# Post-norm RWKV block: both projection halves at the step's head, square sums in the projections' banks, gates ahead of the up projection

## The chip, the cores and the metric

The kernel runs on one core of a Trainium2 chip. The metric is the device time of one execution in microseconds (us). A core has TensorE (matmuls, written PE in the profile; PEld are its weight loads), VectorE (DVE), ScalarE (ACT), GpSimd (POOL) and SyncE (SP), which issues the transfers. Each runs its own instructions in order; they meet at semaphores. Matmuls write PSUM, which has 8 banks of 128 partitions x 512 f32; VectorE and ScalarE read it.

## What is computed

```python
# x: (8, 2048, 256) f32
shifted = x moved by one token;  k_in, v_in, r_in = x*mix + shifted*(1-mix)
k, v, r = k_in @ Wk, v_in @ Wv, sigmoid(r_in @ Wr)      # 256x256
rwkv = scan over tokens (running maximum, numerator, denominator) of k, v
x = layernorm(x + (r * rwkv) @ Wo)
h = layernorm(x) * g1 + b1n
h = gelu(h @ ternary(w1).T + b1)                        # 256 -> 1024
h = layernorm(h) * g2 + b2n                             # over the 1024
x = layernorm(x + h @ ternary(w2).T + b2)               # 1024 -> 256
```

## The kernel before

The 8 sequences are cut into 32 tiles of 512 tokens (`NT` = 32, `TOK` = 512), four to a sequence. The 256 channels are two halves of 128 partitions (`KC` = 2). The tiles go through a software pipeline that is written out by hand: in step i, every engine works on tile i (projections and token scan), i-1 (attention output, residual, first norm), i-2 (second norm's rows, up projection), i-3 (down projection) and i-4 (last norm, store). Steps 0 to 4 and 29 to 35 are unrolled, 5 to 28 run in a loop of four steps a pass. Each engine's `step(i, j)` fixes the order of its work; `here(i)` is true where tile i exists, `at(i, n)` only in step n.

PSUM holds `kvr_ps` (three banks: k, v, r, each for one half of 128 channels x 512 tokens), `up_ps` (three banks, used in turn by the eight chunks of the up projection) and `row_ps` (two banks, for the down projection's four token columns and the attention output).

TensorE in one step: `kvr(i, 0)`, the three projections of the first channel half; `down(i-3, 0, 2)`, two of four token columns; `square_rows(i-3)`, sums over partitions of the squared gelu outputs, into bank `SQ_BANK` = 2 of `up_ps`; `kvr(i, 1)`; `sums(i-3)`, which turns these sums into a column, in the same bank; `down(i-3, 2, 4)`; `turn_h(i-2)`, transposes of the normed rows into banks 0 and 1 of `up_ps`; `att(i-1)`; `up(i-2)`, eight chunks of four matmuls (a bf16 and an f16 part of the hidden state for each of two input halves). Chunk f waits for the gelu of chunk f-3, which frees its bank.

VectorE: `wkv_a(i, h)` scans k of one half for the running maximum and makes `dlt` from it, which also frees the k bank; `z_part` (second residual and statistics of tile i-4) and `stream` (the residual stream of tile i-2) between the halves; `mix(i+1)`, the mixed inputs of the next tile; `density` (scan of the denominator), `steps_of_v`, `gate_arg`, `low_h` (the f16 part of the hidden state), `residual(i-1)`, and `wkv_c`, the scan of the values and the gated output `rwkv`.

ScalarE: `squares(i-3)` in two parts, `values(i, h)` (copies v out of its bank and takes Tanh of r), `copy_down` (down columns to `proj`), `z_end(i-4)` (last norm), `copy_rows` and `copy_sums` (between the two steps of the square sums), `weights(i)` (two Relus on both halves of `dlt`, one Exp), `ln_den`, `high_h` (the bf16 part of the hidden state), `gates(i)`, `gelus(i-2)`. Exp and Ln need one table, Tanh and Gelu another: two loads a step.

GpSimd: `diffs(i+1)` (token differences for the mix), then the row factors of the norms: `rs_ln3(i-4)`, `rs_ln2(i-3)` (needs `proj` and the square sums), `rs_ln1(i-1)`, and `norm_h(i-1)`, the normed rows that `turn_h` transposes in the next step. SyncE loads the columns of x three tiles ahead, the rows two ahead, and stores the result.

In step 2 alone VectorE also makes the constants that the feed-forward part needs (`row_constants`, `bias_consts`), and TensorE the matmuls for them.

Of the kernel before, what the change touches and what calls it, by code (L numbers as in the profile page):

```python
# [40 lines left out]
P = 128  # L41
# [4 lines left out]
SQ_BANK = 2  # L46
# [5 lines left out]
def build(nc, x_in, x_by_channel, Wk, Wv, Wr, Wo, time_decay, time_first, mix_k, mix_v, mix_r,  # L52
# [13 lines left out]
    with ExitStack() as ctx:  # L66
# [199 lines left out]
        def _(pe):  # L266
            def kvr(i, h):
                n = KC * i + h
                to_k, to_v, to_r = (0, dlt_done, k_ready), (1, v_done, v_ready), (2, tr_done, r_ready)
                for w, used, ready in (to_k, to_v, to_r):  # L270
                    if h == 0:
                        pe.wait_ge(mix_done, 6 * i + 2 * (w + 1))
                    if later(n):
                        pe.wait_ge(used, n)
# [26 lines left out]
            def square_rows(i):  # L301
                pe.wait_ge(usq_done, 2 * (i + 1))
                for f in range(FC):
                    g = f % 4 * 32
                    m = pe.matmul(up_ps[g:g + 32, SQ_BANK, :], ones[:, 0:32], usq[:, f, :],  # L305
                                  start=(f < 4), stop=(f >= 4), tile_position=(0, g))
                m.then_inc(sq_ready, 1)

            def sums(i):
                pe.wait_ge(sq_copied, i + 1)  # L310
                for q in range(Q):
                    m = pe.matmul(up_ps[:, SQ_BANK, q:q + 1], sqrow[:, q * P:(q + 1) * P], ones[:, 0:1],
# [3 lines left out]
            def up(i):  # L316
                for f in range(FC):
                    if f >= UP:
                        pe.wait_ge(u_done, FC * i + f - UP + 1)
                    if f == SQ_BANK and at(i, 0):  # L320
                        pe.wait_ge(b1_done, 1)
                    if f == SQ_BANK and here(i - 1):
                        pe.wait_ge(sums_done, i)
# [9 lines left out]
            def down(i, q0, q1):  # L333
                for q in range(q0, q1):
                    t = slice(q * P, (q + 1) * P)
                    if q == 0:
                        pe.wait_ge(u_done, FC * (i + 1))
# [6 lines left out]
                    for f in range(FC):  # L344
                        m = pe.matmul(row_ps[:, q % 2, 0:H + 1], u[:, f, t], w2c[:, f, :],  # L345
# [31 lines left out]
            def step(i, j):  # L377
                if here(i):
                    kvr(i, 0)
                if here(i - 3):  # L380
# [4 lines left out]
                    square_rows(i - 3)  # L385
                if here(i):
                    kvr(i, 1)
                if at(i, 0):
                    weight_sums()
                if here(i - 3):  # L390
                    sums(i - 3)
                    down(i - 3, 2, Q)
                if here(i - 2):
                    if at(i, 2):
                        pe.wait_ge(s_ident, 1)
                    turn_h(i - 2)
                if here(i - 1):
# [7 lines left out]
                if here(i - 2):  # L405
                    up(i - 2)
# [5 lines left out]
        def _(act):  # L412
# [9 lines left out]
            def weights(i):  # L422
                act.wait_ge(dlt_done, KC * (i + 1))
                if later(i):
                    act.wait_ge(rwkv_done, i)
                act.activation(e1, dlt[:], ACT.Relu).then_inc(relu_done, 1)  # L426
                act.activation(e2, dlt[:], ACT.Relu, scale=-1.0).then_inc(relu_done, 1)  # L427
                act.wait_ge(relu_done, 2 * (i + 1))
# [13 lines left out]
            def copy_rows(i):  # L442
# [3 lines left out]
                act.activation(sqrow[:], up_ps[:, SQ_BANK, :], ACT.Copy).then_inc(sq_copied, 1)  # L446

            def copy_sums(i):
# [3 lines left out]
                act.activation(sq_tok[:], up_ps[:, SQ_BANK, 0:Q], ACT.Copy, scale=1.0 / 32).then_inc(sums_done, 1)  # L452

            def gelus(i):
                if later(i):
                    act.wait_ge(down_ready, Q * i)
                for f in range(FC):
# [3 lines left out]
            def gates(i):  # L461
# [4 lines left out]
                               bias=0.5, scale=0.5).then_inc(persist_done, 1)  # L466
                for h in range(KC):
# [40 lines left out]
            def step(i, j):  # L508
                if here(i - 3):
                    squares(i - 3, 0)  # L510
                    squares(i - 3, 1)
# [4 lines left out]
                if here(i - 3):  # L516
                    copy_down(i - 3, 0)
                if here(i - 4):
                    z_end(i - 4)
                if here(i - 3):  # L520
                    copy_down(i - 3, 1)
                    copy_rows(i - 3)
                if here(i):
                    values(i, j, 1)
                if here(i):
                    act.preload_act_table_set("natural_log_exp_and_others")  # L526
                    weights(i)
                if here(i - 3):
                    copy_sums(i - 3)
# [367 lines left out]
```

## Time and profile before

| | us |
|---|---|
| median of 3 runs | 1370.65 (1370.15 to 1370.86) |
| the profiled execution | 1372.81 |
| its span, first to last instruction | 1371.0 |
| TensorE busy in the span | 1255.5 (92%) |
| VectorE busy | 952.4 (69%) |
| ScalarE busy | 880.7 (64%) |
| GpSimd busy | 475.6 (35%) |
| mean granted clock of TensorE | 0.977 of full speed |

A timeline row gives the start in us from the span's start, the length, the engine, the line of the kernel, the operation with output and inputs, and how many like instructions it holds; in brackets the engine's idle time before it, and what ended it. Matmuls overlap and their ends are modelled, so the distance between starts is the better measure of their pace.

### The profile page before, as it was taken

Reading aid. Unit: us, or ns where it says so; the run is one execution under the profiler, and the core shown is the slowest. Engines: PE = TensorE matmul, PEld = TensorE weight load, DVE = VectorE, ACT = ScalarE, POOL = GpSimd, SP = SyncE. Lnnn points to the kernel's source line nnn. Section 1 sums busy time; section 2 is a strip of 40 time slices with the busy share of each in tenths; the row PEclk is TensorE's granted clock in tenths of the full one; section 3 lists DMA queues with packets and bytes.
Section 4 is the critical chain, followed back from the end, with each engine's and each line's share of the span. In section 5 each row is a group of like instructions: output and inputs, shape, how many; then the busy total and the mean of one; then the engine's idle time right before and its main releaser. Section 6 shows DMA issues by size and latency. Waiting matters only on the chain.

```text
span 1371.0 us, 17286 instructions
## 1 busy us (share of the span) xinstructions
PE 1255.5 (92%) x5442; PEld 805.5 (59%) x5442; DVE 952.4 (69%) x1627; ACT 880.7 (64%) x1175; POOL 475.6 (35%) x693
## 2 busy tenths in 40 slices
PE   5458999999999999999999999999999999999995
PEld 2234656665565666556566655656665565666653
DVE  6784777767787766778776677877667787765530
ACT  3463776666677666667766666776666677666553
POOL 3034432234443323444322344432234443222431
PEclk9678999999999999999999999999999999999998
DMA  7001011111101111110111111011111100000000
GB/s 249 0 1 62 10 38 48 46 47 47 44 7 42 46 46 46 46 44 3 44 46 46 46 46 41 6 45 46 46 46 46 40 6 30 32 16 16 17 16 31
DMA packets 47025, 54.06 MB, mean 39 GB/s; under 512 B 3601, under 2 KB 38545, under 8 KB 46993
## 3 DMA queue, kind: packets, MB, share of 16 engines
q1 hardware_dynamic: 46992, 53.66, 12.8%
q8 instruction: 17, 0.28, 0.1%
q14 instruction: 16, 0.12, 0.0%
HBM read 36.88 MB, written 16.78 MB: 39 GB/s over the span
## 4 chain that ended last, share of the span: by engine, by line
PE 57%; ACT 25%; issue 9%; DVE 6%; ACTq 0%; POOL 0%; POOLq 0%; DVEq 0%
PE kvr_ps L276 23%; PE row_ps L345 18%; PE up_ps L327 6%; PE up_ps L329 5%; ACT e L429 4%; PE up_ps L305 4%; DVE hist L570 3%; ACT L526 3%; ACT dlt L468 3%; ACT L540 3%; ACT hT_hi L436 2%; ACT e L426 2%; ACT hist L463 2%; ACT e L427 2%; ACT u L459 1%
## 5 line engine op out<-in xcount | busy, mean ns | idle before, releaser
L345 PE MATMUL row_ps<-w2c,u 128*128 128x257 f32 x2048 | 460.3, 382 | 4.6 <-ACT u L459 2.3
L345 PEld LDWEIGHTS row_ps<-w2c,u 128*128 128x128 f32 x2048 | 386.1, 190 | 74.8 <-issue 16.5
L276 PE MATMUL kvr_ps<-mixed,wkvr 128*128 128x512 f32 x768 | 350.8, 607 | 45.7 <-DVE dlt L564 35.9
L276 PEld LDWEIGHTS kvr_ps<-mixed,wkvr 128*128 128x128 f32 x768 | 146.1, 194 | 234.1 <-issue 182.3
L327 PE MATMUL up_ps<-hT_hi,w_tern 128*128 128x512 bf16 x512 | 195.7, 382 | 43.4 <-ACT u L459 42.1
L561 DVE TENSOR_TENSOR_SCAN hist<-td,hist,kvr_ps 128x512 f32<-128x512 f32 x64 | 82.0, 1282 | 214.4 <-PE kvr_ps L276 214.2
L808 POOL TENSOR_SCALAR rs<-proj 128x4 f32<-128x4 f32 x32 | 25.5, 798 | 590.5 <-ACT proj L475 590.5
L329 PE MATMUL up_ps<-hT_lo,w_tern 128*128 128x512 f16 x512 | 195.3, 381 | 0.0
L459 ACT ACTIVATE u<-up_ps,b1f 128x512 f32<-128x512 f32 x256 | 168.3, 682 | 33.9 <-PE up_ps L329 33.7
L570 DVE TENSOR_TENSOR_SCAN hist<-e,hist 128x512 f32<-128x512 f32 x64 | 78.7, 1271 | 107.3 <-ACT e L429 107.3
L620 DVE SCALAR_TENSOR_TENSOR mixed<-diff,tcol,xT 128x512 f32<-128x512 f32 x192 | 129.8, 745 | 0.1
L475 ACT ACTIVATE proj<-row_ps 128x257 f32<-128x257 f32 x128 | 47.9, 374 | 113.8 <-PE row_ps L345 113.6
L482 ACT ACTIVATE usq<-u 128x2048 f32<-128x2048 f32 x64 | 118.8, 1904 | 1.5
L327 PEld LDWEIGHTS up_ps<-hT_hi,w_tern 128*128 128x128 bf16 x512 | 50.3, 98 | 113.0 <-ACT u L459 56.4
L297 PE MATMUL row_ps<-wo,rwkv 128*128 128x256 f32 x512 | 115.8, 379 | 0.0
L418 ACT ACTIVATE vh<-kvr_ps 128x512 f32<-128x512 f32 x64 | 37.6, 587 | 117.9 <-PE kvr_ps L276 117.9
L487 ACT ACTIVATE z_tok<-z_tok,rs 128x256 f32<-128x256 f32 x128 | 66.3, 589 | 58.9 <-POOL rs L833 58.9
L661 DVE SCALAR_TENSOR_TENSOR z_tok<-proj,rs,x1c 128x256 f32<-128x256 f32 x128 | 85.8, 729 | 25.7 <-POOL rs L821 25.7
L297 PEld LDWEIGHTS row_ps<-wo,rwkv 128*128 128x128 f32 x512 | 94.9, 190 | 12.0 <-issue 0.5
L329 PEld LDWEIGHTS up_ps<-hT_lo,w_tern 128*128 128x128 bf16 x512 | 50.4, 98 | 57.4 <-issue 1.4
L440 ACT ACTIVATE hist<-hist 128x1024 f32<-128x1024 f32 x32 | 33.9, 1060 | 76.9 <-DVE hist L570 76.9
L787 POOL TENSOR_TENSOR rs<-rs,nhalf 128x8 f32<-128x8 f32 x32 | 78.7, 2460 | 2.7
(106 smaller groups left out, 1638.7 us busy)
## 6 DMA issues: line engine op xcount, KB each, us to landing
x_tok<-in_hidden SPq DMA_DIRECT2D x32, 512.0 KB, 3.5
out<-z_tok SPq DMA_DIRECT2D x32, 512.0 KB, 3.3
xT<-in_hidden_by_channel SPq DMA_DIRECT2D x48, 256.5 KB, 4.3
xT<-in_hidden_by_channel SPq DMA_DIRECT2D x16, 256.0 KB, 3.8
u<-in_L_ffn_w SPq DMA_DIRECT2D x1, 1024.0 KB, 7.9
usq<-in_L_ffn_w SPq DMA_DIRECT2D x1, 1024.0 KB, 10.4
wkvr<-in_L_attn_Wk SPq DMA_DIRECT2D x1, 256.0 KB, 2.9
wkvr<-in_L_attn_Wv SPq DMA_DIRECT2D x1, 256.0 KB, 3.2
```

The source lines that it names most:

```text
L276: m = pe.matmul(kvr_ps[:, w, :], wkvr[:, w, c, h * P:(h + 1) * P], mixed[:, w, c, :], start=(c == 0), stop=(c == KC - 1))
L297: m = pe.matmul(row_ps[:, g, q * H:(q + 1) * H], rwkv[:, c, t], wo[:, c, :], start=(c == 0), stop=(c == KC - 1))
L327: pe.matmul(up_ps[:, f % UP, :], w1_tern[:, c, f * P:(f + 1) * P], hT_hi[:, c, :], start=(c == 0), stop=False)
L329: m = pe.matmul(up_ps[:, f % UP, :], w1_tern[:, c, f * P:(f + 1) * P], hT_lo[:, c, :], start=False, stop=(c == KC - 1))
L345: m = pe.matmul(row_ps[:, q % 2, 0:H + 1], u[:, f, t], w2c[:, f, :], start=(f == 0), stop=(f == FC - 1))
L459: act.activation(u[:, f, :], up_ps[:, f % UP, :], ACT.Gelu, bias=b1f[:, f:f + 1]).then_inc(u_done, 1)
L482: act.activation(usq[:, f, :], u[:, f, :], ACT.Square).then_inc(usq_done, 1)
L561: v.tensor_tensor_scan(hist[:, h, MX, 1:TOK + 1], td[:, h:h + 1].broadcast_to([P, TOK]), k, hist[:, h, MX, 0:1], ALU.add, ALU.max).then_in ...
L570: v.tensor_tensor_scan(hist[:, h, DEN, 1:TOK + 1], e1[:, h, :], e2[:, h, :], hist[:, h, DEN, 0:1], ALU.mult, ALU.add).then_inc(den_done, 1)
L620: v.scalar_tensor_tensor(out=mixed[:, w, c, :], in0=diff[:, c, :], scalar=tcol[:, 2 + w, c:c + 1], in1=xT[:, j, c, 0:TOK], op0=ALU.mult, o ...
L661: v.scalar_tensor_tensor(out=z_tok[:, q, :], in0=proj[:, q, 0:H], scalar=rs2[:, 6, q:q + 1], in1=x1c[:, j, q, :], op0=ALU.mult, op1=ALU.ad ...
L787: g.tensor_tensor(rs1[:, 2:4, :], rs1[:, 0:2, :], nhalf[:], ALU.pow).then_inc(rs1_done, 1)
```

## The change

The first and second projection halves follow each other at the head of the step, on TensorE and on VectorE. `turn_h` comes ahead of the last two down columns. `square_rows` writes the v bank of `kvr_ps` and `sums` the k bank (`SQ_BANK` = 1, `SUM_BANK` = 0), each once its last reader of this step is done; they stand between the third and fourth and between the sixth and seventh chunk of `up`, and the gelus are cut at the same places. The first down column waits for the gelus in two parts. ScalarE takes the Relus half by half (`clamps`), moves the second half of the squares and `z_end` behind the gates, and the gates, in two pieces (`persists`, `gammas`), between the down copies; the second table load comes ahead of `high_h`. VectorE cuts `mix` and `z_part` in two and does `wkv_c(i)` ahead of `residual(i-1)`, in step 2 also ahead of the constants.

```diff
 UP = 3
-SQ_BANK = 2
+SUM_BANK, SQ_BANK = 0, 1
 NO_MAX = -1e38
...
                 pe.wait_ge(mix_done, 6 * i + 2 * (w + 1))
+            if h == 0 and w == SUM_BANK and here(i - 4):
+                pe.wait_ge(sums_done, i - 3)
+            if h == 0 and w == SQ_BANK and here(i - 4):
+                pe.wait_ge(sq_copied, i - 3)
             if later(n):
...
     def square_rows(i):
         pe.wait_ge(usq_done, 2 * (i + 1))
+        if here(i + 3):
+            pe.wait_ge(v_done, KC * (i + 4))
         for f in range(FC):
             g = f % 4 * 32
-            m = pe.matmul(up_ps[g:g + 32, SQ_BANK, :], ones[:, 0:32], usq[:, f, :],
+            m = pe.matmul(kvr_ps[g:g + 32, SQ_BANK, :], ones[:, 0:32], usq[:, f, :],
                           start=(f < 4), stop=(f >= 4), tile_position=(0, g))
...
     def sums(i):
         pe.wait_ge(sq_copied, i + 1)
+        if here(i + 3):
+            pe.wait_ge(dlt_done, KC * (i + 4))
         for q in range(Q):
-            m = pe.matmul(up_ps[:, SQ_BANK, q:q + 1], sqrow[:, q * P:(q + 1) * P], ones[:, 0:1],
+            m = pe.matmul(kvr_ps[:, SUM_BANK, q:q + 1], sqrow[:, q * P:(q + 1) * P], ones[:, 0:1],
                           start=True, stop=True)
...
-    def up(i):
-        for f in range(FC):
+    def up(i, f0, f1):
+        for f in range(f0, f1):
             if f >= UP:
                 pe.wait_ge(u_done, FC * i + f - UP + 1)
-            if f == SQ_BANK and at(i, 0):
+            if f == 2 and at(i, 0):
                 pe.wait_ge(b1_done, 1)
-            if f == SQ_BANK and here(i - 1):
-                pe.wait_ge(sums_done, i)
             for c in range(KC):
...
     def down(i, q0, q1):
...
             t = slice(q * P, (q + 1) * P)
-            if q == 0:
-                pe.wait_ge(u_done, FC * (i + 1))
             if q < 2 and here(i + 1):
...
             for f in range(FC):
+                if q == 0 and f % (FC // 2) == 0:
+                    pe.wait_ge(u_done, FC * i + f + FC // 2)
                 m = pe.matmul(row_ps[:, q % 2, 0:H + 1], u[:, f, t], w2c[:, f, :],
...
     def step(i, j):
...
             kvr(i, 0)
+            kvr(i, 1)
+        if at(i, 0):
+            weight_sums()
         if here(i - 3):
...
             down(i - 3, 0, 2)
-            square_rows(i - 3)
-        if here(i):
-            kvr(i, 1)
-        if at(i, 0):
-            weight_sums()
-        if here(i - 3):
-            sums(i - 3)
-            down(i - 3, 2, Q)
         if here(i - 2):
...
             turn_h(i - 2)
+        if here(i - 3):
+            down(i - 3, 2, Q)
         if here(i - 1):
...
         if here(i - 2):
-            up(i - 2)
+            up(i - 2, 0, 3)
+        if here(i - 3):
+            square_rows(i - 3)
+        if here(i - 2):
+            up(i - 2, 3, 6)
+        if here(i - 3):
+            sums(i - 3)
+        if here(i - 2):
+            up(i - 2, 6, FC)
...
+    def clamps(i, h):
+        n = KC * i + h
+        act.wait_ge(dlt_done, n + 1)
+        if later(i):
+            act.wait_ge(rwkv_done, i)
+        act.activation(e1[:, h, :], dlt[:, h, :], ACT.Relu).then_inc(relu_done, 1)
+        act.activation(e2[:, h, :], dlt[:, h, :], ACT.Relu, scale=-1.0).then_inc(relu_done, 1)
+
     def weights(i):
-        act.wait_ge(dlt_done, KC * (i + 1))
-        if later(i):
-            act.wait_ge(rwkv_done, i)
-        act.activation(e1, dlt[:], ACT.Relu).then_inc(relu_done, 1)
-        act.activation(e2, dlt[:], ACT.Relu, scale=-1.0).then_inc(relu_done, 1)
-        act.wait_ge(relu_done, 2 * (i + 1))
+        act.wait_ge(relu_done, 4 * (i + 1))
         act.activation(e12[:], e12[:], ACT.Exp, scale=-1.0).then_inc(e_done, 1)
...
     def high_h(i):
...
             act.wait_ge(sums_ready, i)
-        act.activation(sqrow[:], up_ps[:, SQ_BANK, :], ACT.Copy).then_inc(sq_copied, 1)
+        act.activation(sqrow[:], kvr_ps[:, SQ_BANK, :], ACT.Copy).then_inc(sq_copied, 1)
...
     def copy_sums(i):
...
             act.wait_ge(rs2_done, i)
-        act.activation(sq_tok[:], up_ps[:, SQ_BANK, 0:Q], ACT.Copy, scale=1.0 / 32).then_inc(sums_done, 1)
-
-    def gelus(i):
+        act.activation(sq_tok[:], kvr_ps[:, SUM_BANK, 0:Q], ACT.Copy, scale=1.0 / 32).then_inc(sums_done, 1)
+
+    def gelus(i, f0, f1):
         if later(i):
             act.wait_ge(down_ready, Q * i)
-        for f in range(FC):
+        for f in range(f0, f1):
             act.wait_ge(up_ready, FC * i + f + 1)
...
-    def gates(i):
+    def persists(i):
         act.wait_ge(garg_done, i + 1)
...
                        bias=0.5, scale=0.5).then_inc(persist_done, 1)
+
+    def gammas(i):
+        act.wait_ge(garg_done, i + 1)
         for h in range(KC):
...
     def step(i, j):
-        if here(i - 3):
-            squares(i - 3, 0)
-            squares(i - 3, 1)
         if here(i):
...
             weight_abs()
-        if here(i - 3):
-            copy_down(i - 3, 0)
-        if here(i - 4):
-            z_end(i - 4)
-        if here(i - 3):
-            copy_down(i - 3, 1)
-            copy_rows(i - 3)
-        if here(i):
+        if here(i):
+            clamps(i, 0)
             values(i, j, 1)
-        if here(i):
+            clamps(i, 1)
             act.preload_act_table_set("natural_log_exp_and_others")
...
         if here(i - 3):
-            copy_sums(i - 3)
-            copy_down(i - 3, 2)
+            copy_down(i - 3, 0)
+            squares(i - 3, 0)
+            copy_down(i - 3, 1)
         if here(i):
             ln_den(i)
-        if here(i - 3):
-            copy_down(i - 3, 3)
+            act.preload_act_table_set("gelu_and_others")
         if here(i - 2):
...
             high_h(i - 2)
-        if here(i):
-            act.preload_act_table_set("gelu_and_others")
-            gates(i)
+        if here(i - 3):
+            copy_down(i - 3, 2)
+        if here(i):
+            persists(i)
+        if here(i - 3):
+            copy_down(i - 3, 3)
+        if here(i):
+            gammas(i)
+        if here(i - 3):
+            squares(i - 3, 1)
+        if here(i - 4):
+            z_end(i - 4)
         if at(i, 1):
...
                 act.wait_ge(b1_done, 1)
-            gelus(i - 2)
+            gelus(i - 2, 0, 3)
+        if here(i - 3):
+            copy_rows(i - 3)
+        if here(i - 2):
+            gelus(i - 2, 3, 6)
+        if here(i - 3):
+            copy_sums(i - 3)
+        if here(i - 2):
+            gelus(i - 2, 6, FC)
...
-    def mix(i, j):
+    def mix(i, j, w0, w1):
         v.wait_ge(diff_done, i + 1)
-        for w in range(3):
+        for w in range(w0, w1):
             if later(i):
...
                                    in1=x1c[:, j, q, :], op0=ALU.mult, op1=ALU.add).then_inc(z_done, 1)
+
+    def z_stats(i):
         for q in range(Q):
...
     def step(i, j):
+        early = isinstance(i, int) and i < 3
         if here(i):
...
             ternary_w1()
+        if here(i):
+            wkv_a(i, 1)
+        if early:
+            mix(i + 1, (j + 1) % JT, 0, 3)
+        if at(i, 0):
+            weight_means()
+            cut(w2_raw, w2_pos, 1, w2_cut)
+            norm_cols()
         if here(i - 4):
...
             stream(i - 2, (j - 2) % JT)
-        if here(i):
-            wkv_a(i, 1)
-        if here(i + 1):
-            mix(i + 1, (j + 1) % JT)
-        if at(i, 0):
-            weight_means()
-            cut(w2_raw, w2_pos, 1, w2_cut)
-            norm_cols()
+        if here(i - 4):
+            z_stats(i - 4)
         if here(i):
...
             steps_of_v(i, j)
+        if here(i + 1) and not early:
+            mix(i + 1, (j + 1) % JT, 0, 1)
+        if here(i):
             gate_arg(i)
...
             low_h(i - 2)
+        if here(i + 1) and not early:
+            mix(i + 1, (j + 1) % JT, 1, 3)
+        if here(i):
+            wkv_c(i, j)
         if here(i - 1):
...
             stream(0, 0)
-        if here(i):
-            wkv_c(i, j)
...
     v.wait_ge(carried, 1)
-    mix(0, 0)
+    mix(0, 0, 0, 3)
     steps(step, v)
```

## Rows read from the trace of the kernel before

**Rows 1.** Windows, a steady step: busy (instructions) per engine, granted clock, DMA share, GB/s.

```profile
639.05:679.07 40.02, 38.56 (x170) 24.82 (x168) 29.42 (x52) 27.10 (x37) 14.56 (x22) 1.00 0.14 39
```

**Rows 2.** Waits, whole execution: us in total, times, longest.

```profile
PE up_ps L327 <- ACT u L459: 42.1, 29, 1.5
```

**Rows 3.** Timeline of TensorE, steady step: start, length, instruction, count, idle before.

```profile
639.05 5.31 PE L276 MATMUL kvr_ps<-mixed,wkvr 128*128 128x512 f32 x12
644.20 7.12 PE L345 MATMUL row_ps<-w2c,u 128*128 128x257 f32 x32
651.25 1.92 PE L305 MATMUL up_ps<-usq,ones 128*32 128x512 f32 x16
653.10 5.42 PE L276 MATMUL kvr_ps<-mixed,wkvr 128*128 128x512 f32 x12
658.36 0.95 PE L312 MATMUL up_ps<-ones,sqrow 128*128 128x1 f32 x8
659.16 7.20 PE L345 MATMUL row_ps<-w2c,u 128*128 128x257 f32 x32
...
670.53 0.38 PE L327 MATMUL up_ps<-hT_hi,w_tern 128*128 128x512 bf16 x1
...
674.74 0.39 PE L327 MATMUL up_ps<-hT_hi,w_tern 128*128 128x512 bf16 x1 [1.46 <-ACT u L459]
```

**Rows 4.** Timeline of ScalarE, the same step.

```profile
639.97 3.71 ACT L482 ACTIVATE usq<-u 128x2048 f32<-128x2048 f32 x2
...
659.17 1.28 ACT L526 ACT_TABLE_LOAD   x1
...
662.50 1.91 ACT L429 ACTIVATE e<-e 128x2048 f32<-128x2048 f32 x1
...
668.17 1.26 ACT L436 ACTIVATE hT_hi<-up_ps,g1w 128x512 bf16<-128x512 f32 x2
...
674.02 2.48 ACT L459 ACTIVATE u<-up_ps,b1f 128x512 f32<-128x512 f32 x4
```

**Rows 5.** Timeline of VectorE, the same step.

```profile
640.97 1.28 DVE L561 TENSOR_TENSOR_SCAN hist<-td,hist,kvr_ps 128x512 f32<-128x512 f32 x1 [0.80 <-PE kvr_ps L276]
...
642.95 2.87 DVE L661 SCALAR_TENSOR_TENSOR z_tok<-proj,rs,x1c 128x256 f32<-128x256 f32 x4
...
647.58 1.64 DVE L651 SCALAR_TENSOR_TENSOR x1c<-x_tok,rs,const_row 128x256 f32<-128x256 f32 x4
...
657.11 4.06 DVE L620 SCALAR_TENSOR_TENSOR mixed<-diff,tcol,xT 128x512 f32<-128x512 f32 x6
664.45 2.46 DVE L570 TENSOR_TENSOR_SCAN hist<-e,hist 128x512 f32<-128x512 f32 x2 [3.28 <-ACT e L429]
...
670.54 1.28 DVE L634 TENSOR_TENSOR x_tok<-row_ps,x_tok 128x512 f32<-128x512 f32 x2
...
673.69 2.43 DVE L589 TENSOR_TENSOR_SCAN e<-hist,gap_end,e 128x512 f32<-128x512 f32 x2
...
679.95 0.17 DVE L612 COPY hist<-hist 128x8 f32<-128x8 f32 x1
```

**Rows 6.** Timeline of GpSimd, the same step.

```profile
640.30 2.19 POOL L797 TENSOR_SCALAR hn<-x_tok,rs 128x256 f32<-128x256 f32 x4 [0.30 <-POOL rs L789]
...
668.49 0.87 POOL L808 TENSOR_SCALAR rs<-proj 128x4 f32<-128x4 f32 x1 [18.52 <-ACT proj L475]
...
673.99 0.94 POOL L783 TENSOR_SCALAR rs<-mv 128x4 f32<-128x4 f32 x1 [1.88 <-DVE mv L645]
```

**Rows 7.** Timeline of ScalarE, the last step.

```profile
1356.24 0.39 ACT L475 ACTIVATE proj<-row_ps 128x257 f32<-128x257 f32 x1 [3.09 <-PE row_ps L345]
1365.53 2.07 ACT L487 ACTIVATE z_tok<-z_tok,rs 128x256 f32<-128x256 f32 x4 [8.91 <-POOL rs L833]
```

**Rows 8.** Timeline of TensorE, steps 2 and 3.

```profile
104.75 0.16 PE L373 MATMUL up_ps<-b_hi,w_tern 128*128 128x1 bf16 x1 [4.85 <-DVE const_row L700]
...
122.21 8.87 PE L345 MATMUL row_ps<-w2c,u 128*128 128x257 f32 x32 [2.27 <-issue]
```

More of the change, by code:

```diff
@@ L420, in values, with weights @@
                 act.activation(tr[:, j % 2, h, :], kvr_ps[:, 2, :], ACT.Tanh, scale=0.5).then_inc(tr_done, 1)
-            def weights(i):
-                act.wait_ge(dlt_done, KC * (i + 1))
+            def clamps(i, h):
+                n = KC * i + h
+                act.wait_ge(dlt_done, n + 1)
                 if later(i):
                     act.wait_ge(rwkv_done, i)
-                act.activation(e1, dlt[:], ACT.Relu).then_inc(relu_done, 1)
-                act.activation(e2, dlt[:], ACT.Relu, scale=-1.0).then_inc(relu_done, 1)
-                act.wait_ge(relu_done, 2 * (i + 1))
+                act.activation(e1[:, h, :], dlt[:, h, :], ACT.Relu).then_inc(relu_done, 1)
+                act.activation(e2[:, h, :], dlt[:, h, :], ACT.Relu, scale=-1.0).then_inc(relu_done, 1)
+            def weights(i):
+                act.wait_ge(relu_done, 4 * (i + 1))
                 act.activation(e12[:], e12[:], ACT.Exp, scale=-1.0).then_inc(e_done, 1)
```

## The prediction

> **What bounds the kernel now.** I read the busy times of one steady step first. Every step in the middle takes 40.02 us; TensorE is busy for 38.56 of them at the full clock, VectorE for 29.42, ScalarE for 27.10 [rows 1]. So TensorE is nearly the bound, and only its gaps can be won. The view of the waits says which gap repeats: the up projection waits for a gelu 29 times, 42.1 us in all [rows 2]. TensorE's order of time places it: after twelve matmuls of `up` (three banks filled), the thirteenth waits for the first gelu to free bank 0. The last 20 matmuls of `up` take 4.33 us, 0.2165 each; all 32 would take 6.93, and they take 8.54. The stall therefore costs 1.61 us a step (1.45 shown as idle, the rest hidden in modelled ends) [rows 3]. All else of the step runs without a gap; a step without the stall is 38.41 us.
>
> Why is the first gelu late? ScalarE's order of time shows that it starts as soon as the chain in front of it ends, not when its matmuls do: table load, two Relus, Exp, then (after VectorE's scan) Ln, `high_h`, the second table load, the gates, and at once gelu 0 [rows 4]. The chain begins with the second projection half, which reaches TensorE only 14.05 us into the step, behind `down(0,2)` and `square_rows` [rows 3].
>
> **The change, part by part.** t is time from the start of a step's first projection.
>
> TensorE's own work stays the same. Pieces from [rows 3]: projection half 5.15 or 5.26; two down columns 7.05; square rows 1.85; sums 0.80; `turn_h` and `att` 4.32 together (8 matmuls of 128 columns against 16 of 256, so 0.86 and 3.46); up 0.2165 a matmul. New order: half 0 at t=0, half 1 at 5.2, down(0,2) 10.4, turn_h 17.5, down(2,4) 18.3, att 25.4, up f0-2 28.8, square rows 31.4, up f3-5 33.3, sums 35.9, up f6-7 36.7, end 38.4. The question is only whether each waits. The row and sums matmuls have more neighbours of another type than before. The present seams cost 0.11 at most (half 1, behind the square rows, against half 0); I bound the new ones by 0 and 0.15 a step and take 0.06, 1.7 us over 28 steps.
>
> Handing over the k bank (the new tight place): half 1 now needs `dlt_done` of half 0 right away. Scan starts 1.92 us after the half's first matmul, scan and subtract take 1.98 [rows 5], so `dlt` is there at 3.9, against a need at 5.2: 1.3 spare. The v bank's copy and the r bank's Tanh follow within 0.9 of the last matmul of their half (6.07 from the start of a half to the load that follows its Tanh [rows 3, 4]), and v and r of half 1 come later still, 6.9 and 8.6.
>
> ScalarE: Tanh of half 1 ends at 5.2+6.1=11.3; its two small Relus take half of the 2.05 that the Relu pair takes now, to 12.3; load 1.28, Exp 1.9: `e_done` at 15.5 [rows 4]. Then copy_down 0 (0.4, [rows 7]), half of the squares (3.71/2), copy_down 1: 18.2.
>
> VectorE: half 1's scan and subtract 7.1 to 9.1; `z_part`, `stream` and `z_stats` take the 6.3 that they take now (642.95 to 649.22): 15.4. Just then Exp is done: density 15.5 to 18.0, `steps_of_v` to 19.2, one third of `mix` (4.06/3) 20.6, `gate_arg` 21.8 (the 6.09 from density to residual are its scans 2.46, two operations on 1024 and `low_h`'s two on 512, so 1.2, 1.2 and 1.2) [rows 5].
>
> ScalarE again: Ln 18.2 to 19.3, load 20.5, `high_h` 21.8 (hidden state turned since 18.3), copy_down 2 at 22.3, `persists` 24.4, then it waits for the last down column: copy_down 3 at 25.5 to 25.9. The 4.59 from the end of `high_h` to gelu 0 are a load (1.28), two operations on 1024 and two on 512: 2.1 and 1.2 [rows 4]. `gammas` end at 27.1, second squares 29.0, `z_end` 31.1 (2.07, [rows 7]). Gelu 0 ends at 31.8. Up f3 wants it at 33.3, since the square rows stand between: 1.5 spare. Square rows want the squares at 31.4: 2.4 spare. `att` group 1 wants copy_down 3 at 27.1: 1.2 spare. After that gelus keep TensorE's pace (four in 2.48, against 0.87 a chunk); copy_rows (33.4 to 34.0, by half of `high_h`'s 1.26) precedes the sums at 35.9, and copy_sums ends near 36.9, before the k bank is wanted at 38.4.
>
> VectorE's rest: `low_h` 23.2, two thirds of mix 25.9, `wkv_c` 6.4 long (673.69 to 680.12) to 32.4, `residual` 3.15 (670.54 to 673.69) to 35.6; its next work comes at 40.3. Up f0 wants `low_h` at 28.8. GpSimd: sums of the row before arrive at about -1.4 instead of early in the down projection; `rs_ln2` 3.62, then `rs_ln1` and `norm_h` 8.5 (633.97 to 642.49 with the row at 673.99 put one step back): 10.7, wanted by turn_h at 17.5 [rows 6]. GpSimd's diffs then end near 12.7, wanted at 19.2. SP's x loads wait for the same mixes and residual norms, some us later in a 38 us step with buffers a step or more ahead; the store of z_tok leaves at 31.1 and `z_part` wants the buffer at 47.5. I cost these at nothing.
>
> So in steady steps the stall goes and no other takes its place: 28 steps (4 to 31) times 1.61 = 45.1 us.
>
> Start-up: in step 2 `wkv_c` now stands ahead of `residual(1)`, and the constants follow the residual. TensorE already waits 4.85 for the constant row there [rows 8]. Added: 6.4 for `wkv_c`, and about 2.2 in which VectorE waits for the gates (ending some 2.2 after `low_h`, by ScalarE's load, two gate operations and what it has spare). 8.6 late. Step 3 gives back its stall 1.61, the 2.27 wait ahead of the first down column, and 1.75 of half clock in it (8.87 against 7.12), 5.6 together. Net +3.0; bounds 0 and +6.
>
> Drain: in steps 32 and 33 no projections cover anything. Turn_h there meets `norm_h` at 7 to 10.7 instead of being far behind it: 0 to 3.6 late each time. Against that down(0,2) no longer waits for the last gelu (about 0.9 each, three times), and step 33 has the square rows under the gates. In step 34 the down columns end 14.1 into the step, with neither square rows nor sums between them; then stand copy_down 3, the squares' second half (1.9), `z_end` (2.1), copy_rows and the sums in a row, and `rs_ln2` starts at about 20.6, against 19.5 by the same walk of the present order (0.9 wait, two times 7.05, square rows 1.85, a round over ScalarE of 0.8, sums 0.9, one copy): +1.1 [rows 3, 7]. Sum taken +0.5, bounds -3 and +4.
>
> Total: -45.1 + 1.7 + 3.0 + 0.5 = -39.9. The profiled span of 1371.0 becomes 1331.1, its own time of 1372.8 becomes 1332.9. The median before is 1370.65, 2.2 under the profiled one, so the median forecast is 1330.7 us.
>
> **A rule against the trace.** Exp starts 3.33 after the first table load. The load takes 1.28, which leaves 2.05 for two Relus on 1024; two squares on 2048 take 3.71, so two Relus need about 1.9 [rows 4]. A switch costs little beyond its 1.28 here, and my walk books no more. The Trainium skill, "ScalarE: Activation LUTs", section "What ACT_TABLE_LOAD costs", adds some 1.38 us of drain to each switch; by it the forecast would be about 1337, the rival below, and the trace does not bear it out.
>
> **Rivals.**
> *The stall moves or stays in part* (faster, less). The chain to copy_down 3 has 1.2 spare, the gelu start 1.5, the k bank 1.3. For: three tight places, all with VectorE and ScalarE strictly in order. Against: each is summed from measured rows. 0.3 to 1.2 us a step left makes 1339 to 1364; as a middle 1350.
> *A dearer switch of tables*: if each of the two costs its own 1.28 again where it now stands, `e_done` comes at 16.8, `persists` end at 27.0 and copy_down 3 at 27.4, which is 0.3 past its need; 0.2 us a step, 6: 1337. For: both switches change their neighbours; against: the sum of the rows above.
> *No change that can be told*: the gap closes and 1.4 to 1.6 us of seams and handovers open. 1370. Nothing in the rows is that dear.
> *Slower: ScalarE is late for gelu 0.* Both squares and `z_end` (5.8 us) come from the front of the step, where they had cover, into the chain before the gelus. It costs from the moment that ScalarE is 1.5 behind my walk, and decides for slower from 1.5+1.4=2.9 on. At 3.6 behind, 2.1 a step are lost: 28 x (2.1-1.61) = 14, with start and drain 19: 1390. For: `persists` waits for VectorE's `gate_arg`, which waits for Ln, and each turn adds a handover; against: 1.1 us idle ahead of copy_down 3 takes up what is lost before it.
>
> **How the numbers follow.** Forecast 0.70 (own range 1326 to 1338, from the bounds of seams, start-up and drain); partial stall 0.12; dearer switch 0.04; no change 0.04; slower 0.10. About 0.2% is what a measurement of this kernel can tell from no change. Faster is 0.70+0.12+0.04=0.86, same 0.04, slower 0.10. The range 1325 to 1348 holds the forecast, the switch, and under half of the partial cases.
>
> **What would show it.** Right: a step of 38.4 to 38.6 us; no wait of L327's successor for a gelu in steady steps; the second half's matmuls directly behind the first; gelu 0 ending 1 to 2 us before the fourth chunk; up(0) some 9 us later than before. Wrong: an idle of TensorE ahead of half 1 (VectorE late), of `att` (copy_down 3 late), of the fourth chunk (gelu late), or step times over 39 us without any wait, which would be seams.

## The result and the profile after

| | before | after |
|---|---|---|
| median, us | 1370.4 (4 runs, 1368.77 to 1370.86) | 1321.96 (4 runs, 1320.70 to 1323.81) |
| span of the profiled execution | 1371.0 | 1318.9 |
| a steady step | 40.02 | 38.21 |

The ratio is 0.965, with a 95% interval of 0.9633 to 0.9666: faster by 3.5%. The forecast was 1330.7 with a range of 1325 to 1348. The direction and the mechanism came as told, but the gain is 8.7 us larger, and the time lies 3.0 us under the range. So the question is where another 9 us come from.

First the view of the page that follows the work back from the last instruction. Before, TensorE held 57% of this chain and ScalarE 25%; after, ScalarE is all but gone from it. The first line is before, the second after:

```profile
PE 57%; ACT 25%; issue 9%; DVE 6%; ACTq 0%; POOL 0%; POOLq 0%; DVEq 0%
...
PE 89%; DVE 2%; POOL 1%; ACT 1%; issue 1%; POOLq 0%; ACTq 0%; DVEq 0%
```

The windows of one steady step and of the last three steps (columns as in [rows 1]):

```profile
617.64:655.85 38.21, 38.21 (x169) 24.90 (x168) 28.19 (x50) 27.42 (x39) 10.81 (x22) 1.00 0.13 41
1229.05:1258.14 29.09, 28.13 (x145) 20.26 (x144) 9.81 (x28) 14.63 (x23) 9.52 (x21) 1.00 0.05 19
1258.14:1284.26 26.12, 24.75 (x129) 17.22 (x128) 6.74 (x18) 13.96 (x23) 9.51 (x21) 1.00 0.06 21
1284.26:1318.90 34.64, 17.05 (x89) 13.30 (x87) 6.73 (x24) 10.71 (x18) 6.95 (x18) 0.82 0.09 31
```

In the first row TensorE is busy for all of the step, against 38.56 of 40.02 in [rows 1]. The 28 steps from the fourth on run from 159.08 to 1229.05, 38.213 each.

The waits, whole execution; of the 29 waits for a gelu in [rows 2] one is left, in the drain:

```profile
PE kvr_ps L280 <- DVE dlt L589: 36.8, 2, 21.8
PE up_ps L379 <- DVE const_row L727: 12.4, 1, 12.4
...
PE kvr_ps L311 <- ACT usq L499: 2.3, 1, 2.3
PE up_ps L290 <- POOL hn L832: 1.9, 2, 1.0
...
PE up_ps L333 <- ACT u L473: 0.4, 1, 0.4
```

TensorE's timeline in the steady step, which answers to [rows 3]:

```profile
617.64 10.46 PE L280 MATMUL kvr_ps<-mixed,wkvr 128*128 128x512 f32 x24
627.94 7.12 PE L351 MATMUL row_ps<-w2c,u 128*128 128x257 f32 x32
634.90 1.03 PE L290 MATMUL up_ps<-ident,hn 128*128 128x128 f32 x8
635.77 7.12 PE L351 MATMUL row_ps<-w2c,u 128*128 128x257 f32 x32
642.73 3.62 PE L301 MATMUL row_ps<-wo,rwkv 128*128 128x256 f32 x16
646.18 0.38 PE L333 MATMUL up_ps<-hT_hi,w_tern 128*128 128x512 bf16 x1
...
648.86 1.92 PE L311 MATMUL kvr_ps<-usq,ones 128*32 128x512 f32 x16
650.72 0.39 PE L333 MATMUL up_ps<-hT_hi,w_tern 128*128 128x512 bf16 x1
...
653.32 0.95 PE L320 MATMUL kvr_ps<-ones,sqrow 128*128 128x1 f32 x8
654.13 0.38 PE L333 MATMUL up_ps<-hT_hi,w_tern 128*128 128x512 bf16 x1
```

From start to start, both halves take 10.30 (5.15 and 5.26 before), a pair of down columns 6.96 (7.05), and no row carries a wait. ScalarE's timeline, which answers to [rows 4]:

```profile
628.14 0.60 ACT L431 ACTIVATE tr<-kvr_ps 128x512 f32<-128x512 f32 x1 [1.12 <-PE kvr_ps L280]
...
629.79 1.28 ACT L534 ACT_TABLE_LOAD   x1
631.08 1.91 ACT L443 ACTIVATE e<-e 128x2048 f32<-128x2048 f32 x1
...
640.81 1.06 ACT L479 ACTIVATE hist<-hist 128x1024 f32<-128x1024 f32 x1
642.92 0.39 ACT L492 ACTIVATE proj<-row_ps 128x257 f32<-128x257 f32 x1 [1.05 <-PE row_ps L351]
643.21 1.32 ACT L485 ACTIVATE dlt<-dlt,gbias 128x512 f32<-128x512 f32 x2
644.43 1.90 ACT L499 ACTIVATE usq<-u 128x2048 f32<-128x2048 f32 x1
646.23 2.06 ACT L504 ACTIVATE z_tok<-z_tok,rs 128x256 f32<-128x256 f32 x4
648.20 1.82 ACT L473 ACTIVATE u<-up_ps,b1f 128x512 f32<-128x512 f32 x3
```

Gelu 0 starts at 648.20, 30.56 into the step, and is done 1.9 before the fourth chunk of `up` (650.72) writes its bank. VectorE's timeline shows the other tight handover, the k bank (answers to [rows 5]):

```profile
619.56 1.28 DVE L586 TENSOR_TENSOR_SCAN hist<-td,hist,kvr_ps 128x512 f32<-128x512 f32 x1 [5.00 <-PE kvr_ps L280]
620.88 0.75 DVE L589 SCALAR_TENSOR_TENSOR dlt<-kvr_ps,td,hist 128x512 f32<-128x512 f32 x1
```

It is free 3.99 into the step and wanted at 5.15. In the start-up, TensorE's matmul for the constants waits 12.37 (4.85 in [rows 8]), and step 3 begins at 120.87 (114.63 before):

```profile
111.73 0.16 PE L379 MATMUL up_ps<-b_hi,w_tern 128*128 128x1 bf16 x1 [12.37 <-DVE const_row L727]
```

In the drain `turn_h` waits twice for `norm_h`; the first time:

```profile
1237.13 1.09 PE L290 MATMUL up_ps<-ident,hn 128*128 128x128 f32 x8 [0.96 <-POOL hn L832]
```

### The profile page after: what moved, and what is told of

Read it like the earlier page. It is cut to its first block, busy times and chain, and to the rows that moved or that the text cites. A ratio compares the mean times of both kernels' runs of the same rounds, so it can differ in the third digit from the quotient of the medians.

```text
span 1318.9 us, 17535 instructions
## 1 busy us (share of the span) xinstructions
PE 1239.6 (94%) x5442; PEld 805.9 (61%) x5442; DVE 920.4 (70%) x1627; ACT 889.0 (67%) x1239; POOL 358.0 (27%) x693
## 4 chain that ended last, share of the span: by engine, by line
PE 89%; DVE 2%; POOL 1%; ACT 1%; issue 1%; POOLq 0%; ACTq 0%; DVEq 0%
PE row_ps L351 33%; PE kvr_ps L280 23%; PE up_ps L333 9%; PE up_ps L335 8%; PE row_ps L301 8%; PE kvr_ps L311 4%; PE up_ps L290 2%; PE kvr_ps L320 2%; POOL hn L832 0%; DVE e L614 0%; ACT z_tok L504 0%; POOL rs L822 0%; POOL rs L853 0%; DVE bn L662 0%; DVE e L622 0%
## 5 line engine op out<-in xcount | busy, mean ns | idle before, releaser
L351 PE MATMUL row_ps<-w2c,u 128*128 128x257 f32 x2048 | 455.5, 379 | 0.0
L280 PE MATMUL kvr_ps<-mixed,wkvr 128*128 128x512 f32 x768 | 341.2, 600 | 47.0 <-DVE dlt L589 36.8
L843 POOL TENSOR_SCALAR rs<-proj 128x4 f32<-128x4 f32 x32 | 6.4, 201 | 646.6 <-ACT sq_tok L466 646.6
L499 ACT ACTIVATE usq<-u 128x2048 f32<-128x2048 f32 x64 | 121.5, 1898 | 0.0
L686 DVE SCALAR_TENSOR_TENSOR z_tok<-proj,rs,x1c 128x256 f32<-128x256 f32 x128 | 53.3, 478 | 50.0 <-POOL rs L856 50.0
L614 DVE TENSOR_TENSOR_SCAN e<-hist,gap_end,e 128x512 f32<-128x512 f32 x64 | 78.5, 1268 | 7.8 <-issue 7.8
L431 ACT ACTIVATE tr<-kvr_ps 128x512 f32<-128x512 f32 x64 | 38.1, 596 | 62.6 <-PE kvr_ps L280 62.6
L832 POOL TENSOR_SCALAR hn<-x_tok,rs 128x256 f32<-128x256 f32 x128 | 71.4, 571 | 9.0 <-POOL rs L824 9.0
```

The source lines that it names most:

```text
L280: m = pe.matmul(kvr_ps[:, w, :], wkvr[:, w, c, h * P:(h + 1) * P], mixed[:, w, c, :], start=(c == 0), stop=(c == KC - 1))
L499: act.activation(usq[:, f, :], u[:, f, :], ACT.Square).then_inc(usq_done, 1)
L614: v.tensor_tensor_scan(gap[:, h, :], hist[:, h, PERSIST, 0:TOK], dv[:, h, :], gap_end[:, h:h + 1], ALU.mult, ALU.add).then_inc(gap_done, 1)
L832: m = g.tensor_scalar(hn[:, q, :], x_tok[:, j, q, :], rs1[:, 3, q:q + 1], rs1[:, 5, q:q + 1], ALU.mult, ALU.add)
```

## The experiments

In all diffs `-` is the changed kernel and `+` the experiment, unless said otherwise; they are cut short, `...` marks what is left out, and the comments in them are mine. Each was timed against the kernel before.

### Which part of the change pays: banks_back and halves_apart

banks_back keeps the halves together, and nearly all of the new order of ScalarE and VectorE, but puts the square rows and their sums back among the down columns and into bank 2 of `up_ps`. The squares go back to the head of ScalarE's step, `copy_rows` and `copy_sums` to their columns.

```diff
             down(i - 3, 0, 2)
+            square_rows(i - 3)      # into up_ps bank 2
...
-            down(i - 3, 2, Q)
+            down(i - 3, 2, 3)
+            sums(i - 3)
+            down(i - 3, 3, Q)
...
-            up(i - 2, 0, 3)         # and so on in three pieces
+            up(i - 2, 0, FC)
```

> The changed kernel with one part undone: square rows and sums go back to bank 2 of up_ps and stand among the down columns again (square rows behind the first two, sums behind the third), both squares at the head of ScalarE's step; the projection halves stay together. Theory 1 (the early second half removes the gelu stall, the new banks and places save only seams: a float32 matmul group directly behind the square rows or the sums starts 0.08 to 0.11 late, a bf16 group 0.01): a steady step of 38.4 us instead of 38.21, no gelu stall, 1327 us. Rival (the square rows between the third and fourth chunk are what covers the gelus): the stall of about 1.6 us a step comes back, 1365 us. Rival 2 (no seam cost): 38.2, 1322.

Measured: 1321.77 us (5 runs, 1321.68 to 1324.0), ratio 0.9653 (0.964 to 0.9666), a step of 38.34, no gelu wait in it. Its window and TensorE's timeline:

```profile
619.61:657.95 38.34, 38.34 (x169) 24.90 (x168) 28.47 (x50) 27.75 (x39) 14.07 (x22) 1.00 0.14 41
```

```profile
636.96 1.92 PE L305 MATMUL up_ps<-usq,ones 128*32 128x512 f32 x16
638.82 1.09 PE L286 MATMUL up_ps<-ident,hn 128*128 128x128 f32 x8
639.74 3.64 PE L345 MATMUL row_ps<-w2c,u 128*128 128x257 f32 x16
643.23 0.95 PE L312 MATMUL up_ps<-ones,sqrow 128*128 128x1 f32 x8
644.03 3.72 PE L345 MATMUL row_ps<-w2c,u 128*128 128x257 f32 x16
```

halves_apart is the converse: the kernel before (`-` in this diff) with the new banks and places of square rows and sums alone, in the old order otherwise.

```diff
             down(i - 3, 0, 2)
-            square_rows(i - 3)      # into up_ps bank 2
             kvr(i, 1)
-            sums(i - 3)
             down(i - 3, 2, Q)
...
-            up(i - 2)
+            up(i - 2, 0, 3)
+            square_rows(i - 3)      # into the v bank
+            up(i - 2, 3, 6)
+            sums(i - 3)             # into the k bank
+            up(i - 2, 6, FC)
```

> The kernel before with one part of the change alone: the new banks, square rows and sums between the chunks of the up projection, the halves of the projections as far apart as before (only the two down columns between them), ScalarE and VectorE in their old order. Theory (the chain from the second half to gelu 0 is what bound, and only its start matters): the second half starts 1.9 us earlier, but the last down column, its copy and the attention output then wait for the gates of the same chain; some 1.0 us a step stays lost, 39.2 us a step, 1345 us. Rival (the new place of the square rows covers the stall by itself): no wait left, 38.2 to 38.4 a step, 1322 to 1326. Rival 2 (nothing is gained without the early half): 1365 or more.

Measured: 1338.96 us (5 runs, 1338.17 to 1339.79), ratio 0.9769 (0.9756 to 0.9782). The window, and the second group of `att` in TensorE's timeline:

```profile
621.84:660.67 38.83, 38.48 (x167) 24.72 (x168) 30.11 (x53) 26.91 (x37) 12.06 (x22) 1.00 0.13 41
```

```profile
649.06 1.99 PE L301 MATMUL row_ps<-wo,rwkv 128*128 128x256 f32 x8 [0.25 <-ACT proj L487]
```

| a step, us (median of the kernel) | square rows at the old place | at the new place |
|---|---|---|
| halves apart | 40.02 (1370.4) | 38.83 (1339.0) |
| halves together | 38.34 (1321.8) | 38.21 (1322.0) |

Either part alone ends the gelu stall: the halves together let the chain start earlier, the new places make the fourth chunk later by the square rows that now stand ahead of it. In halves_apart the first gelu ends hardly 0.1 ahead of that chunk. The halves together, with the order of ScalarE and VectorE that goes with them, are worth 1.68 of the 1.81 us alone. No run has that order without the early half, but the two traces tell which of them pays: from the step's start the Tanh of half 1 ends at 20.1 before and at 11.1 after, 9.0 earlier, and from there to gelu 0 ScalarE takes 14.9 before and 19.5 after. So the new order makes this stretch 4.6 longer, and the early half pays for it; gelu 0 starts 4.4 earlier.

The new places alone are worth 1.19, more than I expected; what they leave is one wait of `att` for the down copy (the stretch of `att` and three chunks takes 0.63 longer than after). The rows of ScalarE and VectorE in halves_apart show why that copy is late: VectorE's scan stands idle until Exp is done, Ln waits for the scan, and the copy stands behind Ln. So what is left hangs on the late second half too, and VectorE's own order, with 3.28 idle ahead of the scan, is not on this path.

```profile
643.24 1.91 ACT L441 ACTIVATE e<-e 128x2048 f32<-128x2048 f32 x1
...
645.18 2.46 DVE L588 TENSOR_TENSOR_SCAN hist<-e,hist 128x512 f32<-128x512 f32 x2 [3.28 <-ACT e L441]
...
647.68 1.06 ACT L452 ACTIVATE hist<-hist 128x1024 f32<-128x1024 f32 x1 [2.26 <-DVE hist L588]
648.64 0.37 ACT L487 ACTIVATE proj<-row_ps 128x257 f32<-128x257 f32 x1
```

On top of the first part the second saves 0.13 a step, 3.6 us over 28, and the last three steps give 3.0 of it back (they take about 86.8 in banks_back, 89.85 after): the totals are equal, where I had expected banks_back 5 us above.

### How much spare the handovers have: late_1, late_3 and k_late

late_1 and late_3 put one (1.04 us) or three (2.94 us) copies of weights, into a tile that nobody reads, into ScalarE's order, right ahead of the first gelu. k_late puts two additions of that kind, 2.36 us, on VectorE between scan and subtract of half 0 in each step. All three wait once, at the start, until these weights are loaded.

```diff
+            for part in range(3):       # late_1: once
+                act.activation(idle_out[:, part], wkvr[:, 0:2], ACT.Copy)
             gelus(i - 2, 0, 3)
```

```diff
         v.wait_ge(mx_done, n + 1)
+        if h == 0:
+            for part in range(2):
+                v.tensor_tensor(idle_out[:, part], wkvr[:, 0:2], wkvr[:, 0:2], ALU.add)
```

> The changed kernel with one ScalarE copy of 1024 columns, about 1.05 us, into an unused tile put directly ahead of the gelus of every step: it adds work that the kernel does not need. Theory (gelu 0 ends 1.8 us before the fourth chunk wants it, by the trace after): no change, 1322. Rival (the gelus bind from the first of their delay on, through copy_rows or the last gelus): plus 1.05 x 29, 1352.

Measured: 1322.11 us (4 runs, 1321.39 to 1322.77), ratio 0.9649 (0.9635 to 0.9664), a step of 38.21.

> The same with three such copies, 3.0 us. Theory: the delay less 1.8, so 1.2 us a step, about 35 us more, 1357. It is the rival on the slower side of the prediction made on purpose: a ScalarE that is 3 us late at gelu 0. If the spare is the 1.5 that the prediction worked out: 1.5 a step, 1365. If lateness is given back elsewhere: under 1340.

Measured: 1356.7 us (4 runs, 1355.12 to 1357.6), ratio 0.99 (0.9885 to 0.9915), a step of 39.26. In its view of the waits the stall is back:

```profile
PE up_ps L334 <- ACT u L474: 30.9, 29, 3.3
```

> The changed kernel with two additions of 1024 columns into an unused tile, 2.4 us of VectorE, between the scan and the subtract of half 0: work that the kernel does not need, which makes the k bank free later. Theory (the second half wants the k bank at 5.15 us, and by the trace after it is free at 4.0, 1.16 spare): 2.4 less 1.2, about 1.25 us a step in each of 31 steps, TensorE idle ahead of the second half's first matmul, 1360. Rival (the delay passes down VectorE into Exp and the gates too and costs more than the handover): over 1375. Rival 2 (the handover has more spare than it shows): under 1335.

Measured: 1369.54 us (10 runs, 1367.6 to 1371.16), ratio 0.9992 (0.9983 to 1.0002), steps of 39.48 and, one in four, 39.56, 39.50 on the mean. The window of one, and two rows of TensorE's timeline, one in a start-up step and one in a steady step:

```profile
645.51:684.99 39.48, 38.38 (x168) 24.80 (x169) 30.46 (x52) 27.55 (x39) 11.89 (x22) 1.00 0.13 40
```

```profile
136.74 7.01 PE L281 MATMUL kvr_ps<-mixed,wkvr 128*128 128x512 f32 x12 [3.35 <-DVE dlt L593]
...
651.82 5.42 PE L281 MATMUL kvr_ps<-mixed,wkvr 128*128 128x512 f32 x12 [1.00 <-DVE dlt L593]
```

Of a delay of 1.04 nothing reaches the step, of 2.94 1.05 do: the gelus have 1.9 spare (1.5 predicted). The total of late_3 met my 1357, but in part by luck: I had put all of the 35 us into steady steps, and they hold 29.4; the start-up and the drain hold 1.3 and 5.6. So in the steady step the slower rival would have had to find ScalarE about 3.7 later than it was (1.9, and the 1.8 that a step gained).

Of 2.36 on VectorE 1.28 reach the step: 1.1 spare at the k bank (1.3 predicted). My 1360 for this kernel missed by 9.5, since I booked 1.25 for a step of the start-up too: step 4 begins at 171.50 against 159.08, 12.4 late. In steps 1 to 3 the other waits leave less cover, and in step 3 half 1 waits 3.35 for the bank; the granted clock of the stretch behind that wait is 0.77 (the level of 1.2 GHz for a part of it, after TensorE had stood idle), and the half takes 7.01 instead of 5.42. With 28 x 1.285 = 36.0 this makes 48.4, and the span grew by 48.7. So 2.36 us at this bank take back 1.28 of the 1.80 that a steady step gained, and with the start-up all of the gain.

### Start-up and drain: start_order and best

start_order puts `wkv_c` behind `residual` and the constants again, in steps 0 to 2.

```diff
-            if here(i):
+            if here(i) and not early:
                 wkv_c(i, j)
             ...
                 stream(0, 0)
+            if early and here(i):
+                wkv_c(i, j)
```

> The changed kernel, but in steps 0 to 2 wkv_c stands behind the residual and the constants again, as before the change. Theory: step 2 has TensorE waiting 12.4 us for the constant row, of which some 7.5 come from wkv_c and its wait for the gates; the start of step 3 goes from 120.9 back to about 114.5, the whole to 1315.7. Rival (the half rate of the clock after the long wait, or another engine, sets the start): under 2 us gained, 1320.

Measured: 1312.73 us (5 runs, 1311.83 to 1314.84), ratio 0.9586 (0.9573 to 0.9599). Step 3 begins at 112.73 instead of 120.87. That is also 1.9 ahead of the kernel before (114.63), where I had expected no more than to be back at it. The wait in TensorE's timeline is back to its size before:

```profile
103.38 0.16 PE L379 MATMUL up_ps<-b_hi,w_tern 128*128 128x1 bf16 x1 [4.66 <-DVE const_row L727]
```

best adds an order of its own for the drain: in steps 32 and 33 `turn_h` comes behind the third down column, and step 34 has square rows and sums between the down columns, both squares first on ScalarE, and `z_end` behind the first copy.

```diff
+            if drain:                   # steps 32 and 33
+                down(i - 3, 2, 3)
             turn_h(i - 2)
+            if at(i, NT + 2):           # step 34
+                square_rows(i - 3)
+                down(i - 3, 2, 3)
+                sums(i - 3)
+                down(i - 3, 3, Q)
```

> The changed kernel with the old order of wkv_c in steps 0 to 2, and a drain of its own: in steps 32 and 33 turn_h stands between the third and fourth down column, in step 34 the squares come first on ScalarE and the square rows and sums between the down columns. Theory: against start_order (1312.7) the two waits of 0.95 for the normed rows go, and the last factors start 3 to 3.5 us earlier; 1307.5. Rival (the drain's end hangs on another chain, the last norm of the tile before): 1311 to 1313.

Measured: 1308.31 us (5 runs, 1307.11 to 1309.48), ratio 0.9547 (0.9534 to 0.956), the fastest kernel of the study. The three last steps take 27.91, 24.96 and 31.89, 5.1 less than after; the first of them in its window:

```profile
1220.56:1248.47 27.91, 27.80 (x144) 20.32 (x144) 9.81 (x28) 14.53 (x23) 9.52 (x21) 1.00 0.05 19
```

By the medians 9.2 us of the changed kernel's time are the order of VectorE in steps 0 to 2 (8.1 by the two traces), and 4.4 the drain (5.5 by the traces).

### The seams: rows_ahead, with after_again as its control

rows_ahead moves the square rows from between two chunks of `up` (bf16 and f16) to ahead of `att` (f32), and the squares' second half ahead of Ln on ScalarE. after_again is the changed kernel once more, in the same comparison.

```diff
+            square_rows(i - 3)
             att(i - 1)
-            up(i - 2, 0, 3)
-            square_rows(i - 3)
-            up(i - 2, 3, 6)
+            up(i - 2, 0, 6)
```

> The changed kernel with the square rows moved from between chunks three and four of the up projection to ahead of the attention output, so between two float32 groups, and the second half of the squares early enough for it on ScalarE; the sums stay. Theory (a float32 group directly behind the square rows starts 0.08 to 0.11 late, a bf16 group 0.01): the first attention matmul starts about 0.3 behind the one before it instead of 0.22, a step takes 38.30 instead of 38.21, no wait; 28 x 0.09 = 2.5 us, 1324.5. Rival (the seams depend on the down columns or the banks, not on what follows): 38.21, 1322. Rival 2 (the cover between the third and fourth chunk is needed): a gelu wait of up to 1.8 us a step, over 1335.

> The changed kernel once more, on the same chip and in the same rounds, to set the run above against: 1322 us, 38.21 us a step.

Measured: rows_ahead 1322.61 us (5 runs, 1322.25 to 1323.09), ratio 0.9647 (0.9634 to 0.9661), a step of 38.30; after_again 1322.77 (5 runs, 1320.06 to 1325.25), 0.965 (0.9636 to 0.9663), 38.21. In rows_ahead's timeline of TensorE, `att` takes 3.72 where it takes 3.62 after (642.73 above):

```profile
646.10 1.92 PE L311 MATMUL kvr_ps<-usq,ones 128*32 128x512 f32 x16
647.96 3.72 PE L301 MATMUL row_ps<-wo,rwkv 128*128 128x256 f32 x16
```

The 0.09 a step are seen in the traces; the 2.5 us that they make over 28 steps are under what this comparison of totals can tell.

## Where the prediction was right and where it failed

**Right.** The stall of 1.61 is gone from all 28 steps, no other wait took its place, and the chain through ScalarE ran close to the walk: Exp done at 15.4 (predicted 15.5), copy_down 3 from 25.28 (25.5), gelu 0 done at 31.2 (31.8) and wanted at 33.1 (33.3). `norm_h` ends at 7.1 (10.7), long before `turn_h`. The table switch costs its load and no more: Exp begins 1.29 after the load begins (629.79 and 631.08), with the load right behind the Relu. That is against the drain that the Trainium skill, "ScalarE: Activation LUTs", section "What ACT_TABLE_LOAD costs", adds, so the rival of the dearer switch fell too.

**Failed: the term of the seams, +1.7.** It measured about -5.4: a step is 38.213 and not 38.41 without the stall, -0.20 each, 28 times, so 7.1 of the miss. The step is the sentence that bounds the new seams "by 0 and 0.15". It counted what the change adds and not what it removes, though the row of half 1 (5.26 against 5.15) already showed a seam that would go. A step of 38.21 also lies under the 38.4 to 38.6 that the prediction named as the sign of being right. By pieces: the halves -0.11 (no square rows ahead of half 1), the two down pairs -0.09 each (one stood ahead of the square rows, one behind the sums), square rows and sums +0.01 each, `up` +0.07. The last is the same 92 ns into the square rows, which moved to a new neighbour. banks_back (38.34) puts two such seams back, behind the square rows and behind the sums, 0.13 together, and rows_ahead (38.30) one, 0.09.

**Missed in size: start-up, +3.0 predicted, +0.2 measured** (step 4 begins at 159.08 against 158.84). The row of constants came 7.0 late instead of 8.6: `wkv_c` took its 6.4, but VectorE waited 1.25 for the gates and not 2.2, and came to that wait 0.7 earlier than before, as Exp starts at 91.10 and not at 92.64. The `up` of step 2 then took 8.3 instead of 9.0. Step 3 gave back 6.0 (5.6 predicted). start_order shows that the mechanism was right: `wkv_c` ahead of the constants costs 8.1 us at step 3 (120.87 against 112.73). It also shows a term that the prediction put at nothing: the rest of the change brings step 3 forward by 1.9 (112.73 against 114.63).

**Missed in size: drain, +0.5 predicted, -1.8 measured** (89.85 against 91.69 from step 32's start). `turn_h` waits 0.96 and 0.94 against bounds of 0 to 3.6, because `norm_h` was 3.6 earlier than booked; step 32 and 33 gained 0.8 and 1.9, step 34 lost 0.9 (1.1 predicted).

The misses are 7.1 + 2.8 + 2.3 = 12.2 in the span. The forecast also took 2.2 off because the profiled execution before lay above its median, while the one after (1320.7) lies 1.3 under its own; 12.2 - 2.2 - 1.3 = 8.7, the miss of the median.

**Failed: the range.** All three terms missed to the same side. Even the prediction's own low bounds (0 for seams, 0 for start-up, -3 for the drain) make -48.1 and 1322.5; the range ended at 1325 and did not carry them through.

## What to carry to other kernels

When a stalled chain is moved to the start of a software-pipelined step, walk it with measured durations and then measure the spare at each handover with an idle operation put in; here that is 1.9 and 1.1 us, and 2.36 us put in at the smaller used up the whole gain. Count the seams that a reordering removes as well as those it adds: once TensorE is full, a tenth of a microsecond in each of 28 steps is what the next comparison is about. Unrolled start and end steps have other critical chains than the steady step, so give them their own order; here that was worth 13.7 us, more than a quarter of what the change itself brought.

## What the runs showed of the hardware

**Seams between groups of matmuls.** The price is by neighbours (distances between the starts of single matmuls in the traces). In the kernel before, the first projection matmul behind the square rows (32 columns of weights) starts its successor after 534 ns against 429 within the group, +105; the first down matmul behind the sums (one column) after 300 against 217, +84; the last matmul ahead of the square rows after 307 against 215, +92, before and after alike. A bf16 chunk behind the square rows loses 11 ns and behind the sums none, a transpose 56 (165 in place of 109, banks_back). So in this kernel the small-column groups stand best ahead of bf16 work; in rows_ahead `att` behind the square rows again begins with 320 ns in place of 215. The same prices stand behind a wait, with no such group near: half 1 of k_late begins with 533 in place of 429, the group of `att` behind the wait in halves_apart with 320 in place of 216, the transposes behind the drain's wait with 164 in place of 109, and the chunk behind the gelu wait before with 226 in place of 216. What a group loses behind the square rows may thus be what any restart of TensorE costs it; no run tests that by itself.

**Some operations of VectorE and GpSimd go slower beside each other.** Before, GpSimd's first operation on the residual norm's statistics stands beside VectorE's scan of the values (673.99 in [rows 6]); after, VectorE idles there (the 5.00 ahead of 619.56 above; the GpSimd operation starts at 619.48). Two groups of the view by line, before and then after (busy us, mean ns of one | idle before and what ended it):

```profile
L661 DVE SCALAR_TENSOR_TENSOR z_tok<-proj,rs,x1c 128x256 f32<-128x256 f32 x128 | 85.8, 729 | 25.7 <-POOL rs L821 25.7
L783 POOL TENSOR_SCALAR rs<-mv 128x4 f32<-128x4 f32 x32 | 29.8, 932 | 119.5 <-DVE mv L645 96.2 <-DVE x1c L651 23.2
```

```profile
L686 DVE SCALAR_TENSOR_TENSOR z_tok<-proj,rs,x1c 128x256 f32<-128x256 f32 x128 | 53.3, 478 | 50.0 <-POOL rs L856 50.0
L818 POOL TENSOR_SCALAR rs<-mv 128x4 f32<-128x4 f32 x32 | 6.3, 196 | 74.8 <-DVE mv L670 45.0 <-DVE x1c L676 27.5
```

The same GpSimd operation on four numbers a partition takes 932 ns before and 196 after, VectorE's part of `z_part` 729 and 478; before, it runs beside GpSimd's token differences, after, it follows them. Not every overlap costs: GpSimd's third such operation after, at 620.02, stands beside VectorE's scan of k, which reads PSUM, and takes 0.20. In halves_apart it is `stream` that stands beside `norm_h`, and its four operations take 3.52 against 1.66 after, with `norm_h` 2.59 against 2.19. GpSimd's busy time fell from 475.6 to 358.0 us with the same 693 instructions. Both engines have room, so none of it is on the path that sets the time; it is why `norm_h` was ready 3.6 earlier than my walk, which used the old durations: from the first factor of this norm to the end of `norm_h` it is 8.5 before and 5.2 after, and `rs_ln2` takes 2.9 instead of 3.6. That the overlap is the cause is read from the timelines and was not tested by a run of its own.
